# Late expert tiles: weights fetched again from HBM, or read where they lie in SBUF

**Profile.** One profiled execution on the slowest core, in us unless ns is written; L12 is line 12 of the kernel. 1 busy time (PEld: TensorE's weight loads), 2 busy tenths in 40 slices (PEclk: granted clock), 3 DMA queues, 4 the chain that ended last, 5 costly groups with the idle time before them and its releaser, 6 DMA issues.

```text
span 60.2 us, 1445 instructions
## 1 busy us (share of the span) xinstructions
PE 47.8 (79%) x456; PEld 44.9 (75%) x456; DVE 33.2 (55%) x187; ACT 23.7 (39%) x85; POOL 28.9 (48%) x53
## 2 busy tenths in 40 slices
PE   2999779999999999968779990999999911997000
PEld 2999568979999979967758990999999901996000
DVE  0027994469388998998053762966668530053000
ACT  4501476598275980780414440542355310210000
POOL 5602692000009402916767777677777666000740
PEclk9999999999999999999999999999999997559955
DMA  0494499999999930400225987988411111100010
GB/s 0 137 314 85 112 328 337 294 357 346 325 298 345 303 85 13 22 0 0 44 50 100 332 104 198 305 221 263 86 48 49 54 44 41 40 0 11 26 49 0
DMA packets 12819, 8.68 MB, mean 144 GB/s; under 512 B 2970, under 2 KB 11097, under 8 KB 12807
## 3 DMA queue, kind: packets, MB, share of 16 engines
q1 hardware_dynamic: 11570, 7.02, 42.6%
q0 software_dynamic: 640, 1.23, 8.0%
q10 hardware_dynamic: 597, 0.28, 1.6%
HBM read 7.43 MB, written 1.22 MB: 144 GB/s over the span
## 4 chain that ended last, share of the span: by engine, by line
PE 40%; DVE 16%; DMA 14%; issue 12%; POOL 10%; SPq 1%; POOLq 1%; ACT 1%; DVEq 0%; ACTq 0%
PE bank L1016 11%; PE bank L1003 11%; DMA gat<-token_rows,src_row 7%; DMA x_sb<-in_x 7%; POOL gat L348 6%; PE bank L938 3%; PE bank L895 3%; POOL out L353 2%; PE bank L881 2%; POOL rstd L314 2%; DVE top_at L651 2%; PE bank L944 2%; PE bank L994 1%; PE bank L930 1%; DVE stats L534 1%
## 5 line engine op out<-in xcount | busy, mean ns | idle before, releaser
L353 POOL DMA_INDIRECT out<-y_sb,dst_row x10 | 9.9, 993 | 7.8 <-DVE y_sb L799 5.6
L853 PE MATMUL bank<-ones_bf 128*128 128x128 bf16 x164 | 11.9, 240 | 1.2 <-POOL ones_bf L294 1.2
L853 PEld LDWEIGHTS bank<-ones_bf 128*128 128x128 bf16 x164 | 11.2, 109 | 1.2 <-POOL ones_bf L294 1.2
L348 POOL DMA_INDIRECT gat<-token_rows,src_row x10 | 9.8, 978 | 4.5 <-issue 2.7
L314 POOL TENSOR_TENSOR rstd<-varp,half 128x4 f32<-128x4 f32 x4 | 4.1, 1027 | 12.4 <-DVE varp L617 8.8
L1016 PE MATMUL bank<-w_sb,hT 128*128 128x128 f32 x56 | 7.8, 280 | 0.0
L1003 PE MATMUL bank<-xsT,w_sb 128*128 128x128 f32 x56 | 7.3, 277 | 0.5 <-ACT xsT L471 0.5
L471 ACT COPY xsT<-bank 128x128 f32<-128x128 f32 x10 | 2.7, 266 | 12.6 <-PE bank L994 11.1
L1003 PEld LDWEIGHTS bank<-xsT,w_sb 128*128 128x128 f32 x56 | 6.8, 193 | 0.7 <-ACT xsT L471 0.7
L1016 PEld LDWEIGHTS bank<-w_sb,hT 128*128 128x128 f32 x56 | 6.9, 191 | 0.1
L777 DVE TENSOR_SCALAR xs<-gat 128x128 f32<-128x128 f32 x9 | 3.6, 405 | 4.9 <-DMA gat<-token_rows,src_row 4.7
(11 more groups left out here) (156 smaller groups left out, 84.2 us busy)
## 6 DMA issues: line engine op xcount, KB each, us to landing
w_sb<-in_L_ffn_w SPq DMA_DIRECT2D x7, 256.0 KB, 7.2
w_more<-in_L_ffn_w SPq DMA_DIRECT2D x6, 256.0 KB
w_sb<-in_L_ffn_w SPq DMA_DIRECT2D x1, 1024.0 KB, 8.4
w_sb<-in_L_ffn_w SPq DMA_DIRECT2D x1, 768.0 KB, 4.7
token_rows<-rows SPq DMA_DIRECT2D x2, 272.0 KB, 4.7
x_sb<-in_x SPq DMA_DIRECT2D x2, 256.0 KB, 3.8
b_wide<-in_L_ffn_b SPq DMA_DIRECT2D x1, 448.0 KB, 7.8
b_more<-in_L_ffn_b SPq DMA_DIRECT2D x3, 64.0 KB
```

The costliest lines, as they stand in the source:

```text
L348: pool.indirect_dma_start(gat[:, j, :], None, rows_dram, bass.IndirectOffsetOnAxis(src_row[:, j:j + 1], 0)).then_inc(gathered[j % RING], 16)
L353: pool.indirect_dma_start(out_dram, bass.IndirectOffsetOnAxis(dst_row[:, j:j + 1], 0), y_sb[:, j, :], None, bounds_check=N - 1, oob_is_err ...
L853: pe.matmul(to[:, 0:P], ones_bf[:, :], ones_bf[:, :], start=True, stop=True)
```

**Old kernel.**

| | before |
|---|---|
| median of three executions | 60.98 us (60.23 to 62.2) |
| span of the profiled execution | 60.2 us |
| PE, DVE, POOL, ACT busy | 79%, 55%, 48%, 39% |
| DMA | 8.68 MB, HBM read 7.43 MB |

**Reference program.**

```python
x = x + xattn(layernorm(x), ctx)            # ctx: 2 x 77 x 128
# then x = x + ffn(layernorm(x)), with
logits = einsum('bsd,de->bse', x, gate_w) + gate_b
scores = softmax(logits, axis=-1)
topk_s, topk_i = top_k(scores, 2)
dispatch = einsum('bske,bsk->bse', one_hot(topk_i, 8), topk_s)
out = zeros_like(xf)
for i in range(8):
    wi = wf[:, i:i + 1]                     # wf: dispatch as tokens x experts
    h = relu(xf * wi @ w1[i] + b1[i])       # w1[i]: 128 x 512
    y = h @ w2[i] + b2[i]                   # w2[i]: 512 x 128
    out = where(wi > 0, y, out)
```

**Modification.** SBUF now holds w1, w2 and b2 of all eight experts: expert 0's w1 and w2 are loaded once the rows are stored, and b2 is spread for eight experts in place of seven. The four transfers of each late tile become one, a DMA that copies w1 from SBUF to SBUF at an address in a register. w2, b1 and b2 of late tiles are read in place: each engine first loads the expert's number from the table into a register (expert_of). TensorE waits for the copy of w1 alone, and, before tile 0, for expert 0's load.

```diff
-        w1_sb = sb("w1_sb", [P, S, H])
-        w2_sb = sb("w2_sb", [P, S, C, D])
+        w1_sb = sb("w1_sb", [P, E, H])
+        w2_sb = sb("w2_sb", [P, E, C, D])
-        w1_more, w2_more = sb("w1_more", [P, T, H]), sb("w2_more", [P, T, C, D])
-        b1_more, b2_more = sb("b1_more", [P, T, C]), sb("b2_more", [P, T, D])
+        w1_more = sb("w1_more", [P, T, H])
...
+        def expert_of(engine, j):
+            return None if j < S else engine.value_load(table[0:1, j - S:j - S + 1], min_val=0, max_val=E - 1)
 
         def w1_of(j, c):
-            return (w1_sb[:, j] if j < S else w1_more[:, j - S])[:, c * P:(c + 1) * P]
-
-        def w2_of(j, c):
-            return w2_sb[:, j, c, :] if j < S else w2_more[:, j - S, c, :]
-
-        def b1_of(j, c):
-            return b1T[:, j + 1, c:c + 1] if j < S else b1_more[:, j - S, c:c + 1]
-
-        def b2_of(j):
-            return b2_wide[:, j, :] if j < S else b2_more[:, j - S, :]
+            return (w1_sb[:, j + 1] if j < S else w1_more[:, j - S])[:, c * P:(c + 1) * P]
+
+        def w2_of(j, e, c):
+            return w2_sb[:, j + 1, c, :] if j < S else w2_sb[:, bass.ds(e, 1), c, :].rearrange("p a d -> p (a d)")
+
+        def b1_of(j, e, c):
+            return b1T[:, j + 1, c:c + 1] if j < S else b1T[:, bass.ds(e, 1), c:c + 1].rearrange("p a c -> p (a c)")
+
+        def b2_of(j, e):
+            return b2_wide[:, j + 1, :] if j < S else b2_wide[:, bass.ds(e, 1), :].rearrange("p a d -> p (a d)")
...
             sp.dma_start(rows_store[:, :, EXT:], rows[:, :, :, EXT:].rearrange("p b i c -> p (b i) c")).then_inc(rows_stored, 16)
+            sp.dma_start(w1_sb[:, 0], w1[0]).then_inc(expert0_loaded, 16)
+            sp.dma_start(w2_sb[:, 0], w2[0].rearrange("(c p) d -> p c d", p=P)).then_inc(expert0_loaded, 16)
             sp.wait_ge(table_ready, 1)
             tiles = sp.value_load(table[0:1, T:T + 1], min_val=T, max_val=J)
 
-            def fetch_weights(k):
+            def copy_w1(k):
                 e = sp.value_load(table[0:1, k:k + 1], min_val=0, max_val=E - 1)
-                here = more_loaded[k]
-                sp.dma_start(w1_more[:, k, :], w1[bass.ds(e, 1)].rearrange("e d h -> d (e h)")).then_inc(here, 16)
-                sp.dma_start(w2_more[:, k], w2[bass.ds(e, 1)].rearrange("e (c p) d -> p (e c) d", p=P)).then_inc(here, 16)
-                sp.dma_start(b1_more[:, k, :], b1T[:, bass.ds(e, 1), :].rearrange("p e c -> p (e c)")).then_inc(here, 16)
-                sp.dma_start(b2_more[:, k, :], b2[bass.ds(e, 1)].to_broadcast([P, D])).then_inc(here, 16)
-
-
+                sp.dma_start(w1_more[:, k, :], w1_sb[:, bass.ds(e, 1), :].rearrange("p a h -> p (a h)")).then_inc(
+                    w1_copied[k], 16)
+
+            sp.wait_ge(experts_loaded, 16 * (2 + S))
+            sp.wait_ge(expert0_loaded, 32)
             sp.wait_ge(gathered[1], 16)
-            fetch_weights(0)
+            copy_w1(0)
...
             def relu_half(j):
-                if j >= S:
-                    act.wait_ge(more_loaded[j - S], 64)
+                e = expert_of(act, j)
                 act.wait_ge(act_h_ps, j + 1)
...
             def relu_half(j):
-                if j >= S:
-                    dve.wait_ge(more_loaded[j - S], 64)
+                e = expert_of(dve, j)
                 dve.wait_ge(dve_h_ps, j + 1)
...
             def add_b2(j):
 
+                e = expert_of(dve, j)
                 if j >= 2:
                     dve.wait_ge(y_ready, j - 1)
...
-                dve.tensor_tensor(xb2[:, j % 2], gat[:, j, 0:D], b2_of(j), ALU.add).then_inc(xb2_ready, 1)
+                dve.tensor_tensor(xb2[:, j % 2], gat[:, j, 0:D], b2_of(j, e), ALU.add).then_inc(xb2_ready, 1)
...
                 if j >= S:
-                    pe.wait_ge(more_loaded[j - S], 64)
+                    pe.wait_ge(w1_copied[j - S], 16)
...
             def layer2(j):
+                e = expert_of(pe, j)
                 if j >= 2:
...
-                    ins = pe.matmul(y_bank[j % 2][:, 0:D], hT[:, j % 2, c], w2_of(j, c), start=c == 0, stop=c == C - 1)
+                    ins = pe.matmul(y_bank[j % 2][:, 0:D], hT[:, j % 2, c], w2_of(j, e, c), start=c == 0, stop=c == C - 1)
...
             pe.wait_ge(experts_loaded, 16 * (2 + S))
+            pe.wait_ge(expert0_loaded, 32)
             pe.wait_ge(table_ready, 1)
```

More of the change, by code:

```diff
@@ L136, in xattn_moe_kernel @@
         part_ie = sb("part_ie", [P, J])
-        b2_wide = sb("b2_wide", [P, S, D])
+        b2_wide = sb("b2_wide", [P, E, D])
         neg_mean, own_scale = sb("neg_mean", [P, T]), sb("own_scale", [P, T])
@@ L156, in xattn_moe_kernel @@
         b2_loaded = sem("b2_loaded")
+        expert0_loaded = sem("expert0_loaded")
         pool_chain, dve_chain = sem("pool_chain"), sem("dve_chain")
@@ L179, in xattn_moe_kernel @@
         gathered = [sem(f"gathered{k}") for k in range(RING)]
-        more_loaded = [sem(f"more_loaded{k}") for k in range(T)]
+        w1_copied = [sem(f"w1_copied{k}") for k in range(T)]
         late_stored = [sem(f"late_stored{j}") for j in range(T, J)]
@@ L246, in _ @@
             for lo_e, hi_e in ((1, E // 2), (E // 2, E)):
-                sp.dma_start(w1_sb[:, lo_e - 1:hi_e - 1], w1[lo_e:hi_e].rearrange("e d h -> d e h")).then_inc(experts_loaded, 16)
+                sp.dma_start(w1_sb[:, lo_e:hi_e], w1[lo_e:hi_e].rearrange("e d h -> d e h")).then_inc(experts_loaded, 16)
                 for e in range(lo_e, hi_e):
-                    sp.dma_start(w2_sb[:, e - 1], w2[e].rearrange("(c p) d -> p c d", p=P)).then_inc(experts_loaded, 16)
-            sp.dma_start(b2_wide[:, :, :], b2[1:].rearrange("e d -> (e d)").rearrange("(a f) -> a f", a=1)
-                         .to_broadcast([P, S * D])).then_inc(b2_loaded, 16)
+                    sp.dma_start(w2_sb[:, e], w2[e].rearrange("(c p) d -> p c d", p=P)).then_inc(experts_loaded, 16)
+            sp.dma_start(b2_wide[:, :, :], b2.rearrange("e d -> (e d)").rearrange("(a f) -> a f", a=1)
+                         .to_broadcast([P, E * D])).then_inc(b2_loaded, 16)
             for b in range(B):
@@ L275, in _ @@
                     more.enter_context(sp.If(tiles > j))
-                    fetch_weights(j - S)
+                    copy_w1(j - S)
             sp.wait_ge(y_stored, 16 * T)
@@ L478, in relu_half @@
                     act.activation(hT[:, j % 2, c], act_h_bank[j % 2][:, c * P:(c + 1) * P], ACT.Relu,
-                                   bias=b1_of(j, c)).then_inc(act_h_ready, 1)
+                                   bias=b1_of(j, e, c)).then_inc(act_h_ready, 1)
             act.wait_ge(own_scale_ready, 1)
@@ L785, in relu_half @@
                     dve.tensor_scalar(hT[:, j % 2, c], dve_h_bank[j % 2][:, (c - HALF) * P:(c - HALF + 1) * P],
-                                      b1_of(j, c), 0.0, ALU.add, ALU.max).then_inc(dve_h_ready, 1)
+                                      b1_of(j, e, c), 0.0, ALU.add, ALU.max).then_inc(dve_h_ready, 1)
             def add_b2(j):
+                e = expert_of(dve, j)
                 if j >= 2:
```

**Outcome.** Run time went up by 7.5%.

| | before | after |
|---|---|---|
| median | 61.59 us (60.23 to 63.38) | 65.86 us (64.31 to 70.05) |
| ratio, 95% interval | | 1.0745 (1.0571 to 1.0919) |
| span of the profiled execution | 60.2 us | 65.4 us |
| HBM read | 7.43 MB | 6.25 MB |

The change makes the kernel slower by 7.45%, about 4.5 us. Executions of one kernel lie up to 12% apart (59.0 to 66.3 us for the kernel before), mostly with the clock that TensorE is granted in them; medians here are of all executions, ratios with an interval of the few quickest ones alone.

The account below looks back on a forecast made before the run. It took TensorE to pace the ten expert tiles and the long branch's start to set the end. From the 60.98 us median, -1.0 + 0.1 + 1.0 us, near nothing, gave 61.1 us, range 59.7 to 62.5.

Parts of the forecast that it names:

- The gather: Before tile 4's transpose: without late weight fetches, the 4.28 us gather lands about 1 us sooner; gain bounded by 1.54 us.
- The reads before the branch: On VectorE (about 0.4 us) and TensorE (another 0.6 us): expert-number reads start the long branch some 1.0 us later.
- Reads after it hide behind its wait: After the long branch on TensorE's queue, before the last tile: further expert-number reads hide behind the branch's wait.
- The recorded 1.0 us: The forecast's loss from expert-number reads: the long branch, whose start sets the end, starts some 1.0 us later.
- Expert 0: Its load goes out near 24 us on nearly idle queues, lands about when tile 0 starts (28.95 us); given 0.1 us.
- The base: The kernel before, from which the sum starts: median 60.98 us; eight matmuls after the branch take 2.04 us, 0.89 before.

**Why the prediction was wrong.**

The prediction was 61.1 us, no change: 1.0 us back from an earlier gather, 1.0 us lost by reads of expert numbers before a long branch, 0.1 us for loading expert 0. The measured ratio is 1.0745, some 4.5 us.

**Main cause: the reads of the expert number into registers, with the instructions that come with them, around a branch that already sets the end.** With the experts written into the program on TensorE, ScalarE and VectorE, and all else of the change kept, the kernel took 61.51 us beside 60.91 us for the kernel before. With this on TensorE alone it took 61.63 us, where the changed kernel took 63.70 us and the kernel before 61.55 us in the same session. From layer 1 of tile 7, the first late tile, to the last result, the changed kernel took 14.14 us in its second trace and the kernel before 10.92; the two traces without any reads, with and without the wait for expert 0's load, took 8.99 and 10.84. What this edit takes out is the reads and their code together: TensorE's program has 540 instructions before and with the experts written in, 1002 in the changed kernel.

**The gather: right.** The gather of tile 4's rows was to land about 1 us sooner once late weights were no longer fetched. With neither reads nor a wait for expert 0, the gather took 3.51 us for 4.28, tile 4's transpose came 10.72 us after the matmuls that find the slots, 11.59 before, and the kernel ended at 0.9872 of the kernel before (0.983 to 0.9915).

**The reads before the branch: right.** They were to start the long branch on TensorE's queue, before the last tile, 1.0 us later. From layer 1 of tile 7 to layer 1 of tile 9 the changed kernel took 7.66 us for 6.48; with the experts written in on TensorE alone it took 6.52. In the changed kernel's second trace the branch starts at 47.0 us, exactly as before, although TensorE turned tile 4 1.2 us earlier (36.49 for 37.73): that lead had gone into the reads. A branch of 3.8 us is partly hidden by the matmuls still queued when it starts. The reads used that up: the hole behind it grew from 2.52 to 3.18 us.

**The failed step: "Reads after it hide behind its wait."** From layer 1 of the last tile to the last result the changed kernel took 6.48 us for 4.44. Two things were missed. First, the longer code gave TensorE a second hole, of 0.52 to 0.79 us in three traces, in the middle of layer 2; with the same instructions moved 64 places on in the program the hole was gone and the stretch was 4.58 us. The reads themselves stayed there, so it was their code that cost, by its place. The traces show what the hole probably waits for: a 16 KB instruction transfer (queue q8) starts about 47.9 us, behind the start of the long branch at 47.0 us, and a second about 51.4 us, behind its end at 50.8 us; the second hole ended at 53.92 us, 2.5 us after the second transfer began, as the branch had ended 2.9 us after the first. The kernel before has the same two transfers, at 47.9 and 51.5 us, and no second hole. The trace does not name the engine that q8 serves.

Second, the clock. The view by stretches (PE busy, PEld, DVE, ACT, POOL, granted clock, DMA share, GB/s) of the kernel before, from the last layer 1 to the last result:

```profile
50.90:55.40 4.50, 4.34 (x24) 4.17 (x24) 1.10 (x4) 0.63 (x2) 0.00 (x0) 0.66 0.07 17
```

of the changed kernel, run again:

```profile
51.00:57.40 6.40, 5.74 (x24) 5.15 (x24) 1.21 (x5) 0.62 (x2) 0.64 (x1) 0.50 0.04 9
```

and of the two traces without any reads, the second with the wait for expert 0 gone too:

```profile
50.30:53.40 3.10, 2.92 (x24) 2.75 (x24) 1.12 (x5) 0.62 (x2) 0.22 (x1) 1.00 0.07 20
...
49.40:54.00 4.60, 4.50 (x24) 4.24 (x24) 1.10 (x4) 0.62 (x2) 1.37 (x2) 0.63 0.10 28
```

The same 24 matmuls of the end run at the low level (1.2 GHz) partly before, throughout in the changed kernel, and not at all or partly without reads. After the holes of 2.01 and 2.28 us eight matmuls took 1.13 us, after the holes of 2.52 us and more 1.67 to 2.05 us; but after the 2.28 us the clock fell later, and that end, with no reads, took 4.61 us. So a slow end needs no reads. With the second hole the clock did not come back before the end: 6.44 to 6.73 us in three traces, against 4.44 to 4.65 us in the four with the clock low for part of it. So the reads are paid twice, as a later branch (1.2 us) and by the second hole with the clock behind it (about 2 us). The recorded 1.0 us was the first of the two. With the code moved 64 places the trace lost the second, but the time fell less: the quickest execution took 63.16 us, where the changed kernel's took 64.31 and 63.52 us in its two sessions. In that trace the clock had also fallen in front of tile 4, which came 1.1 us later (11.79 for 10.68 us).

The Trainium skill, Runtime: NRT & Kernel Launch, section "Instruction fetch mechanics", says that a taken branch to code outside the two pages at hand waits for a DMA fetch of that page. The traces fit this: the branch that is taken costs 3.4 to 3.9 us in eight traces, those not taken 65 and 86 ns.

**Expert 0: mis-sized, but not the cause.** Its load was to cost 0.1 us. TensorE's tile 0 waited 1.55 us behind it; in the first trace after, SyncE took 1.10 and 0.80 us to issue the two transfers. In the changed kernel's second trace, with a granted clock of 1.00 from tile 0 to tile 4, this vanished in the wait for tile 4's gather (10.68 us from the slot matmuls to tile 4's transpose with the wait, 10.72 and 10.79 without); in four traces where the clock fell to 0.70 to 0.72 behind it, tile 4 came 1.1 to 1.4 us later (11.79 to 12.06). With the wait taken away alone the ratio was 1.0831 (1.0553 to 1.111), no better than 1.0745. Taken away from the kernel without reads, it brought the median from 61.51 to 59.46 us and the quickest execution from 59.92 to 58.65: once the reads are gone, this term is worth 1.3 to 2 us.

**The base.** The sum started from a trace whose end already ran partly at the low level, at a granted clock of 0.66. Side by side, that trace spans 60.2 us and the changed kernel's second 61.8: only 1.6 of the 4.5 us. The kernel before has executions of 59.0 to 59.5 us with a granted clock of 0.98 to 0.99 over the whole, and that was room to lose. Their trace was not taken, so how their end looks stays open, and with it the split of the 2 us that remain with the experts written in on TensorE alone (60.97 against 59.0 us) between ScalarE's and VectorE's reads and the clock.

**What to carry to other kernels.**

A register read is not a small cost of 0.5 us where the queue's lead hides a longer wait: find the branch, fetch or load that the lead covers, and price the read there. Transfers that are already hidden are worth little to remove (1.3% here), so don't pay for it on the engine that paces the stage. Before adding instructions to code behind a far branch, look at what the clock and the next piece of code do there.

**What was not expected of the hardware.**

- An unrun block of 64 instructions, placed earlier in TensorE's program, took 1.9 to 2.1 us off the stretch behind the branch (6.48 and 6.73 to 4.58 us), by the place of the code alone.
- A read of a table entry took TensorE's queue 303 to 397 ns for the load and some 150 ns for the register work in the late tiles, and 487 to 494 ns for the load of the first one of the program.
- The copy of 256 KB within SBUF landed in 2.9 us; with three of them in place of the twelve transfers, nine of them from HBM, the gathers' median landing fell from 3.8 to 2.9 us.
- A longer hole behind the branch came with a lower clock right after it: after 2.01 and 2.28 us the first eight matmuls took 1.13 us, after 2.52 to 3.29 us 1.67 to 2.05 us. After the 2.28 us the clock fell behind those eight.
